# Half of a group's output sums moved to the first unit of the next but one group

**Profile.** The page is one execution under the profiler, slowest core; times in us unless marked ns, Lnnn a source line. Parts: engine busy times, 40 slices in busy tenths (PEclk is TensorE's granted clock), DMA queues, the critical chain, the costliest instruction groups (busy, mean ns, idle before and its releaser), DMA issues. The chain is left out here.

```text
span 1225.9 us, 27573 instructions
## 1 busy us (share of the span) xinstructions
PE 1168.6 (95%) x7997; PEld 542.7 (44%) x7997; DVE 950.6 (78%) x2128; ACT 756.2 (62%) x1461; POOL 955.8 (78%) x561
## 2 busy tenths in 40 slices
PE   4699999999999999999999999999999999968898
PEld 2144444444444444444444444444444444425675
DVE  7676788888888787878787888787878888767762
ACT  4066767666666766666666666666666666654443
POOL 5277898989899898988898989897978878873321
PEclk9599999999999999999999999999999999999999
DMA  5334444343444344444444443444444434330000
GB/s 129 109 65 97 94 98 105 88 103 88 109 97 106 82 95 93 99 91 95 99 91 107 94 105 79 109 98 97 97 97 96 95 81 99 68 70 1 18 26 26
DMA packets 55765, 107.14 MB, mean 87 GB/s; under 512 B 6144, under 2 KB 25056, under 8 KB 55728
## 3 DMA queue, kind: packets, MB, share of 16 engines
q0 software_dynamic: 18784, 67.70, 29.2%
q1 hardware_dynamic: 36162, 38.65, 9.9%
q10 hardware_dynamic: 782, 0.33, 0.1%
HBM read 22.51 MB, written 8.39 MB: 25 GB/s over the span
## 5 line engine op out<-in xcount | busy, mean ns | idle before, releaser
L1245 DVE TENSOR_REDUCE rowmax<-row_bank 128x1 f32<-128x512 f32 x1024 | 662.3, 684 | 185.0 <-PE row_bank L1052 180.8
L1196 ACT ACTIVATE prob<-col_bank 128x512 f32<-128x512 f32 x1024 | 554.6, 594 | 263.8 <-PE col_bank L1071 262.7
L1081 PE MATMUL out_bank<-prob,v_op 128*64 128x512 f32 x2048 | 534.5, 594 | 0.2 <-ACT prob L1196 0.2
L1355 POOL TENSOR_TENSOR addend<-prob 128x1024 f32<-128x1024 f32 x128 | 323.1, 2524 | 45.9 <-ACT prob L1196 45.9
L1355 POOL TENSOR_TENSOR quad<-prob 128x1024 f32<-128x1024 f32 x128 | 335.1, 2618 | 20.1 <-ACT prob L1196 20.0
L1052 PE MATMUL row_bank<-k_op,q_op 72*64 72x512 bf16 x2048 | 326.9, 387 | 13.4 <-DMA q_op<-q_parts 8.9
L1071 PE MATMUL col_bank<-q_op,k_op 74*64 74x512 bf16 x2048 | 317.1, 382 | 3.4 <-DMA q_op<-max_rows 2.4
L1071 PEld LDWEIGHTS col_bank<-q_op,k_op 74*64 74x64 bf16 x2048 | 118.0, 109 | 246.9 <-ACT prob L1196 208.1
L1052 PEld LDWEIGHTS row_bank<-k_op,q_op 72*64 72x64 bf16 x2048 | 122.5, 109 | 153.1 <-DVE rowmax L1245 54.9
L1081 PEld LDWEIGHTS out_bank<-prob,v_op 128*64 128x64 f32 x2048 | 152.9, 136 | 67.3 <-issue 8.0
L1360 POOL DMA_DIRECT2D quad<-addend x128 | 112.4, 878 | 77.4 <-POOL addend L1355 72.8
(11 more groups left out here) (202 smaller groups left out, 805.6 us busy)
## 6 DMA issues: line engine op xcount, KB each, us to landing
quad<-addend POOLq DMA_DIRECT2D x128, 512.0 KB, 5.4
k_op<-k_parts SPq DMA_DIRECT2D x64, 144.0 KB
q_op<-q_parts SPq DMA_DIRECT2D x192, 48.0 KB
v_op<-v_all SPq DMA_DIRECT2D x32, 256.0 KB, 5.9
q_parts<-along_parts SPq DMA_DIRECT2D x11, 192.0 KB, 2.1
k_parts<-along_parts SPq DMA_DIRECT2D x33, 64.0 KB, 2.1
out<-y_out SPq DMA_DIRECT2D x8, 256.0 KB, 2.3
q_op<-max_rows SPq DMA_DIRECT2D x64, 4.0 KB
```

The costliest lines, as they stand in the source:

```text
L1081: last = nc.tensor.matmul(out_bank[ih * VW:(ih + 1) * VW, :], v_op[slot // 2][:, t, :], outs.halves(prob[:, t, :])[:, :, ih, :], start=(t ...
L1196: nc.scalar.activation(prob[:, t, h * HALF:(h + 1) * HALF], col_bank[h][:, :], ACT.Exp).then_inc(exp_done, 1)
L1245: nc.vector.tensor_reduce(rowmax[:, parity, t, h:h + 1], row_bank[h][:, :], AX.X, ALU.max).then_inc(max_done, 1)
L1355: pool.tensor_tensor(dst, prob[:, 2 * k, :], prob[:, 2 * k + 1, :], ALU.add).then_inc(pair_done, 1)
```

**Old kernel.**

| what | value |
|---|---|
| time, median of 3 runs | 1229.66 us (1228.99 to 1229.75) |
| profiled execution, its own time | 1227.82 us |
| span of the profiled execution | 1225.9 us |
| TensorE (PE) busy | 1168.6 us, 95% |
| VectorE (DVE) busy | 950.6 us, 78% |
| GpSimd (POOL) busy | 955.8 us, 78% |
| ScalarE (ACT) busy | 756.2 us, 62% |
| output sums on VectorE (L389) | 70.8 us in 76 instructions |

**Reference program.**

```python
q = _lin(xn, Wq, bq).reshape(b, n, H, HD) / np.sqrt(HD)       # b 4, n 1024, H 16, HD 8
k = _lin(xn, Wk, bk).reshape(b, n, H, HD)
score = softmax(einsum('bihd,bjhd->bhij', q, k), axis=-1)
v = _lin(xn, Wv, bv).reshape(b, n, R, HD)                     # R 8
out = einsum('bhij,bjrd->bihrd', score, v)
comp = concatenate([qv, out], axis=-1) @ Ws.T + bs
comp = softmax(comp, axis=3)
out = (comp * out).sum(axis=3).reshape(b, n, DIM)             # the "output" sums
out = res + _lin(out, Wf, bf)
...
```

**Patch.** An "output" step names the first tile and the one after the last. The eight tiles of a group stood in five instructions of unit 3, (3,1) to (3,7). Now four tiles stand in three instructions of unit 3, and the other four, CARRIED, in one instruction at (0,6) of the next group, which is the next but one after the group that the tiles belong to. The last group sums its carried tiles at (3,7). Group 1 is written out ahead of VectorE's loop, since it carries nothing.

```diff
-                (3, 1): [("output", 0, 1)],
-                (3, 2): [("output", 1, 2)],
-                (3, 5): [("output", 2, 3)],
-                (3, 6): [("output", 3, 7)],
-                (3, 7): [("output", 7, 8)],
+                (3, 2): [("output", 0, 1)],
+                (3, 5): [("output", 1, 2)],
+                (3, 6): [("output", 2, 4)],
             }
-
-            def group(G, first, last, along):
+            CARRIED = ("output", 4, 8)
+
+            def group(G, first, last, along, carried=True):
...
+                        if (s, t) == (0, 6) and carried:
+                            mix.step(dve, G - 2, (G - 2) // GPB, (G - 2) % GPB, *CARRIED)
+                        if last and (s, t) == (3, 7):
+                            mix.step(dve, G - 1, (G - 1) // GPB, (G - 1) % GPB, *CARRIED)
...
-            group(0, True, False, True)
-            with dve.Fori(1, PAIRS_ALONG) as G:
+            group(0, True, False, True, False)
+            group(1, False, False, True, False)
+            with dve.Fori(2, PAIRS_ALONG) as G:
```

**After the run.** Run time stayed within half a per cent, down by 0.19%.

The changed kernel took 1226.75 us (median of 22 runs, 1224.2 to 1231.1) beside 1229.7 us for the kernel before on the same chips (22 runs, 1226.71 to 1233.51). The ratio is 0.9981, with a 95% interval of 0.9972 to 0.999. By the ratio that is about 2.3 us faster (the two medians lie 2.95 us apart), where 7.6 us were forecast. The profiled execution took 1226.05 us, 1.77 us less than before, and its span was 1224.2 us.

What follows compares the result with a forecast made beforehand. TensorE was taken to bound the attention loop, held up by VectorE at group ends. Saving 0.54 us in each of 14 groups, 7.6 us, with small gains left out, gave 1222.0 us, range 1218.0 to 1226.5 us.

Steps and rivals of the forecast that it cites:

- VectorE held TensorE at the end of a group: Four-tile sum of 2.02 us in (3,6) frees score banks late; TensorE loses 0.54 us at next group's (0,0).
- the sum over the four tiles that are carried over fits into (0,6): At (0,6), 1.74 us idle for 2.02 us of work; VectorE about 0.28 us late, absorbed by two banks without TensorE waiting.
- The sum: 14 groups ... times 0.54 us, is 7.6 us: At (0,0): the 0.54 us loss won back in each of 14 groups, 7.6 us in all.
- The count: 14 groups said to sum four tiles in (3,6) while TensorE still needs the row banks.
- small gains from taking the sum away from (3,1): Small gains from step (3,1), named but left out of the forecast sum, no size given.
- The strongest way to the other side: Statistics 1.6 us later in (0,6) delay GpSimd's denominator sums for (2,6): half a microsecond in 14 groups, about 1234 us.

**Why the prediction was right on the wait and wrong in its sum.**

**The main cause.** (Steps are written (unit of the group, step of the unit); a group is four units of eight steps.) The change took 0.56 us from step (0,0) in 11 groups, 6.2 us in all. Ten of these groups follow a store of projected parts, and there 4.8 of their 5.6 us came back at the end of step (0,7), eight steps later. TensorE waited there for the small transfer of row maxima that unit 1 needs. SyncE issues it behind a store and the loads of another unit, and it landed together with a 512 KB transfer of GpSimd's, which took 6.4 to 6.9 us beside those loads. With the store issued later and the same work done, the loads came 2.84 us earlier, GpSimd's transfer took 4.6 to 5.7 us, and the wait was gone in all groups: the changed kernel took 1220.79 us instead of 1226.75 us. The kernel before, altered in the same way, took 1228.81 us beside 1229.58 us, no measurable difference. Each of the two repairs alone brings little, because each wait hides the other.

**Right: VectorE held TensorE at the end of a group.** The prediction said that a sum over four tiles in (3,6) freed late the banks of scores that VectorE reads, and so cost 0.54 us at (0,0). The step went from 2.29 to 1.73 us in the groups concerned, and the remaining sum over two tiles took 1.08 us where 1.1 us was estimated.

**Right: the sum over the four tiles that are carried over fits into (0,6).** It took 2.10 us in place of 1.74 us of idle time, and no wait of TensorE for row maxima followed. It also fits only where it was put, ahead of the normalization statistics of that step. Behind them it lengthened step (1,0) from 1.75 to 2.10 us in the mean, and the kernel took 1229.9 us.

**The step that failed: "The sum: 14 groups ... times 0.54 us, is 7.6 us".** It took a wait that is removed for time that is won, without asking what TensorE would meet next. In the kernel before, in the groups behind a store that had the wait, the transfer of row maxima mostly landed 16.4 to 16.9 us after the start of step (0,0), and TensorE came for it at 17.06 us, with the 0.56 us of the old wait in that time. Without that wait it would come at 16.50 us. The margin from landing to use was 0.2 to 0.6 us, of which 0.12 us passes between landing and use even when TensorE stands waiting, so that 0.07 to 0.51 us could be won, in no group the whole 0.56 us. Two groups waited there before the change already, 0.45 and 0.17 us. The one group with the wait and no store ahead of it had a margin of 1.98 us, and it kept its gain whole.

Nor could the transfer move forward along with TensorE: in the changed kernel it landed at 16.7 to 17.35 us. GpSimd runs at its own pace there. Its subtraction that the store waits for ends 18.3 us after it starts a product of the mixing in unit 2, ahead of the steps that were shortened, so that measured from step (0,0) this end went from 0.91 to 1.07 us. The loads follow the store and so came no earlier (from 4.82 to 4.95 us after (0,0)). GpSimd's 512 KB transfer was issued only about 0.2 us earlier, ran beside the loads for longer, and took 6.6 us in the group shown instead of 6.1 us.

**The count was off as well.** Of the 14 groups only 11 had the wait for VectorE. In the other three, at the start of groups 12 to 14, TensorE stood 0.52 to 0.65 us for its row maxima transfer at (0,0) and step (0,0) itself already took 1.72 to 1.75 us; nothing was to be had there. By 11 groups the sum would have been 6.2 us.

**Left out, and not small beside what remained.** The prediction left out small gains from taking the sum away from (3,1). Step (3,3) became 0.14 us shorter in 10 groups, 1.4 us; which of the moved sums did that was not run alone. The sum that the prediction did count brought 6.2 - 5.1 = 1.1 us, other steps cost 0.5 us, and 2.0 us remain in the loop. That the change came out faster thus rests at least as much on the term left out as on the one forecast.

**The strongest way to the other side** was GpSimd made late by the statistics, with its denominator sums late at (2,6). GpSimd did wait 1.51 us for VectorE's moments in (0,6), but step (2,6) kept its 4.32 us. GpSimd has a wait later in the group, before a product of the mixing, that takes up the delay. With the statistics put first its wait fell to 0.35 us, and the transfer of row maxima was as late as in the changed kernel.

**What to carry to other kernels.**

When a wait of the bounding engine is to be removed, list what it consumes in the steps right behind it and how long before use each of these arrives; the smallest of these margins limits the gain. Here a margin of 0.2 to 0.6 us stood against a gain of 0.56 us, and most of the gain came back as a wait. For a small transfer on which the next step depends, look at all that is in flight when it is issued, in other engines' queues too. Here it landed with GpSimd's bulk transfer, and what set that landing was how late SyncE's loads came, behind a store that waits for another engine. To issue the small transfer ahead of GpSimd's was not tried. Two waits that hide each other make a repair that measures as nothing alone worth 0.48% beside another.

**What was not expected of the hardware.**

A transfer of 4 KB took from 1.8 to 6.3 us from issue to landing in the loop of the changed kernel, and what decided was whether GpSimd's 512 KB transfer was in flight when it was issued. For unit 0 it was mostly issued 0.34 us ahead of GpSimd's and landed after 1.8 us, 3.1 us before that one. For unit 3 it was in several groups issued 0.2 to 0.3 us behind GpSimd's, and it landed after 4.3 to 4.6 us, 0.07 to 0.15 us behind that one. For unit 1, the case of this document, it took 5.8 us in the group shown, and 3.9 us when the store was issued after it (issued at 11.08 us and landed at 14.95 us after the group's start).

Its landing scatters between groups of one execution. In the kernel before, of the groups behind a store, most were at 16.3 to 16.9 us after the group's start, but two at 17.28 and 17.55 us, with the same program around them. In these two GpSimd's transfer took 6.7 and 7.0 us, where it took 5.9 to 6.6 us in the other groups behind a store; why it did stays open.
